# Attention with a ring of four PSUM banks, three banks of scores, and value groups two at a time

## The diff under test

PSUM has eight banks: before, four for scores, three for the ring and one for the accumulated output; now three, four and one. Scores go round the three banks by the number of the tile. Slots 0 to 7 are issued two at a time after pairs 4, 7, 10 and 13, slots 8 and 9 together at the start of the next chunk, and slot 10 alone after its pair 2, as before. The blocks of maxima are dealt anew over the pairs.

```diff
-BANKS = 3
+BANKS = 4
+SBANKS = 3
...
-        S, A, O = pst("scores", [128, 4, CH]), pst("ring", [128, BANKS, CH]), pst("out_acc", [128, CH])
+        S, A, O = pst("scores", [128, SBANKS, CH]), pst("ring", [128, BANKS, CH]), pst("out_acc", [128, CH])
...
-        slot_at = {3: (0,), 4: (1,), 6: (2,), 7: (3,), 9: (4,), 10: (5,), 12: (6,), 14: (7,), 15: (8,)}
-        slot_late = {0: (9,), 2: (10,)}
-        peaks = (3, 1, 3, 3, 4, 1, 3, 2, 1, 4, 3, 0, 3, 1)
+        slot_at = {4: (0, 1), 7: (2, 3), 10: (4, 5), 13: (6, 7)}
+        slot_late = {0: (8, 9), 2: (10,)}
+        peaks = (3, 3, 3, 2, 3, 2, 2, 3, 1, 3, 3, 0, 3, 1)
...
-                            nc.scalar.activation(P[:, j % NP, k, :], S[:, 2 * (j % 2) + k, :], ACT.Exp,
+                            nc.scalar.activation(P[:, j % NP, k, :], S[:, (2 * j + k) % SBANKS, :], ACT.Exp,
...
-                pe.wait_ge(exp_done, exf.next())
                 e = 2 * j + i
-                m = nc.tensor.matmul(S[:, 2 * (j % 2) + i, :], KS[h % 2][0:98, e * 128:(e + 1) * 128], QS[h % 2][0:98, cols(c)], start=True, stop=True)
+                pe.wait_ge(exp_done, ex.value(e - SBANKS + 1 if e >= ET % SBANKS else e - ET % SBANKS + 1))
+                m = nc.tensor.matmul(S[:, e % SBANKS, :], KS[h % 2][0:98, e * 128:(e + 1) * 128], QS[h % 2][0:98, cols(c)], start=True, stop=True)
```

More of the change, by code:

```diff
@@ L383, in _ @@
         def _(dve):
-            for s, k in ((ring_free[0], 1), (ring_free[1], 1), (ring_free[2], 1), (exp_done, 4), (pv_done, 2 * SLOTS), (sum_done, ADDS), (o_copied, 1), (primed, 1)):
+            for s, k in (*[(f, 1) for f in ring_free], (exp_done, 4), (pv_done, 2 * SLOTS), (sum_done, ADDS), (o_copied, 1), (primed, 1)):
                 nc.vector.memset(M4[:, 0:1], 0.0).then_inc(s, k)
@@ L537, in _ @@
             xb, vr, mc, mrd, rc = Tally(), Tally(), Tally(), Tally(), RingCount()
-            exf, ex, sm, oc = Tally(), Tally(4), Tally(ADDS), Tally(1)
+            ex, sm, oc = Tally(4), Tally(ADDS), Tally(1)
             def room(lay, what, counted=True):
@@ L643, in chunk @@
                     sm.n += ADDS
-                heads(pe, chunk, lambda h: rc.per([lays[h, 1, more]]) + [(mc, 1), (mrd, 1), (exf, ET), (ex, ET), (sm, ADDS), (oc, 1)])
+                heads(pe, chunk, lambda h: rc.per([lays[h, 1, more]]) + [(mc, 1), (mrd, 1), (ex, ET), (sm, ADDS), (oc, 1)])
                 for k in range(SLOTS - sum(len(x) for x in slot_late.values()), SLOTS):
@@ L664, in _ @@
             rc.advance(prologue)
-            batches(pe, batch, rc.per(batch_lays) + [(xb, 1), (vr, 1), (mc, CHUNKS), (mrd, CHUNKS), (exf, ET * CHUNKS), (ex, ET * CHUNKS),
+            batches(pe, batch, rc.per(batch_lays) + [(xb, 1), (vr, 1), (mc, CHUNKS), (mrd, CHUNKS), (ex, ET * CHUNKS),
                                 (sm, ADDS * CHUNKS), (oc, CHUNKS)])
```

## The program it belongs to

```python
xn = group_norm(x, gn_w, gn_b)                       # (4, 128, 64, 64)
q, k, v = qkv(xn)                                    # 4 heads of 32 channels, 4096 tokens
attn = einsum('bhcd,bhce->bhde', q, k) * C ** (-0.5)
attn = softmax(attn, axis=-1)                        # over 4096 keys
out = einsum('bhde,bhce->bhcd', attn, v)
out = einsum('oc,bchw->bohw', proj_w, out) + proj_b
return out + xn
```

## The kernel as it stood

| what | value |
| --- | --- |
| time, median of 3 | 6381.86 us |
| profiled execution, its time / span | 6382.09 / 6380.2 us |
| whole span: PE, DVE, ACT, POOL busy | 90, 82, 68, 78% |
| granted TensorE clock over the span | 0.965 |
| 2000 to 2500 us: PE busy | 471.75 of 500 us |
| 2000 to 2500 us: DVE, ACT, POOL busy | 383.91, 367.28, 423.77 us |
| 2000 to 2500 us: granted clock | 0.98 |

### Profiler output for the unedited kernel

One profiled execution on the slowest core, in us unless ns is written; L12 is line 12 of the kernel. 1 busy time (PEld: TensorE's weight loads), 2 busy tenths in 40 slices (PEclk: granted clock), 3 DMA queues, 4 the chain that ended last, 5 costly groups with the idle time before them and its releaser, 6 DMA issues. The chain is left out here.

```text
span 6380.2 us, 97770 instructions
## 1 busy us (share of the span) xinstructions
PE 5726.3 (90%) x24940; PEld 1842.9 (29%) x24940; DVE 5240.8 (82%) x6585; ACT 4349.7 (68%) x6882; POOL 4956.1 (78%) x3376
## 2 busy tenths in 40 slices
PE   5999999999999999999999999868888888888878
PEld 2222222222222222222222222223333333333335
DVE  7777777777777777777777777559999999999986
ACT  3777766777767677777677777666666666666633
POOL 2888887888888888888788888627877877877851
PEclk8999999999999999999999999979999999999989
DMA  1000000000000000000000000014444444444421
GB/s 64 0 1 1 0 1 1 1 1 0 1 1 0 2 0 1 1 0 1 1 0 1 0 0 1 4 54 141 143 141 145 143 142 143 142 144 141 146 77 53
DMA packets 80501, 293.39 MB, mean 46 GB/s; under 512 B 6725, under 2 KB 8560, under 8 KB 79728
## 3 DMA queue, kind: packets, MB, share of 16 engines
q1 hardware_dynamic: 78988, 289.68, 13.2%
q10 hardware_dynamic: 1252, 0.64, 0.0%
HBM read 279.81 MB, written 10.49 MB: 45 GB/s over the span
## 5 line engine op out<-in xcount | busy, mean ns | idle before, releaser
L373 POOL TENSOR_TENSOR prob_sums<-prob_sums,probs 128x512 f32<-128x512 f32 x2560 | 3255.4, 1272 | 534.8 <-ACT probs L511 358.0
L511 ACT ACTIVATE probs<-scores,qk_scale 128x512 f32<-128x512 f32 x4096 | 2497.6, 690 | 985.3 <-PE scores L572 961.0
L401 DVE TENSOR_REDUCE block_max<-ring 128x1 f32<-128x512 f32 x4096 | 2602.8, 685 | 620.9 <-PE ring L551 611.6
L551 PE MATMUL ring<-k_stack,q_stack 96*128 96x512 f16 x4096 | 1570.1, 389 | 124.7 <-DVE k_stack L412 82.1
L1204 POOL TENSOR_TENSOR l_state_c<-l_state,l_bc_rows 128x1024 f32<-128x1024 f32 x512 | 1203.7, 2360 | 401.3 <-DVE l_state L1166 396.5
L585 PE MATMUL out_acc<-probs,v_tiles 128*32 128x512 f32 x8192 | 1478.9, 606 | 38.6 <-POOL prob_sums L373 30.1
L572 PE MATMUL scores<-q_stack,k_stack 98*128 (+1 forms) x4096 | 1404.5, 384 | 39.4 <-DVE q_stack L422 22.1
L586 PE MATMUL out_acc<-probs,ones_sq 128*1 128x512 f32 x2560 | 1308.1, 592 | 0.0
L1166 DVE TENSOR_TENSOR_SCAN l_state<-l_decay,l_h_in 128x1024 f32<-128x1024 f32 x512 | 1170.1, 2285 | 16.6
L984 PE MATMUL l_y_acc<-l_state_c,l_ident 128*128 128x512 f32 x2048 | 1023.2, 634 | 178.4 <-POOL l_state_c L1204 178.3
L1096 ACT ACTIVATE l_decay<-l_delta,l_A 128x504 f32<-128x504 f32 x1024 | 669.7, 706 | 377.4 <-DVE l_state L1166 229.4
(11 more groups left out here) (220 smaller groups left out, 3956.0 us busy)
## 6 DMA issues: line engine op xcount, KB each, us to landing
l_bc_rows<-l_bc_dram SPq DMA_DIRECT2D x256, 1024.0 KB, 5.1
x_all<-in_x SPq DMA_DIRECT2D x4, 2048.0 KB, 15.0
out<-out_tile SPq DMA_DIRECT2D x32, 256.0 KB, 2.0
l_bc_dram<-l_bc_rank SPq DMA_DIRECT2D x32, 64.0 KB, 4.9
conv_wt<-in_l_wt SPq DMA_DIRECT2D x1, 576.0 KB, 22.6
conv_wr<-in_l_wr SPq DMA_DIRECT2D x1, 576.0 KB, 3.6
qk_w<-in_qk_w ACTq DMA_DIRECT2D x1, 256.0 KB
l_w_in<-in_l_w_in SPq DMA_DIRECT2D x1, 256.0 KB
```

The source lines that it names most:

```text
L373: nc.gpsimd.tensor_tensor(PA[:, q, :], src(0) if i == 0 else PA[:, q, :], src(e), ALU.add).then_inc(sum_done, 1)
L401: nc.vector.reduce_max(M8[:, n % DT, n // DT:n // DT + 1], bank, AX.X).then_inc(free, 1)
L511: nc.scalar.activation(P[:, j % NP, k, :], S[:, 2 * (j % 2) + k, :], ACT.Exp, scale=t.qk_scale[:, 1:2]).then_inc(exp_done, 1)
L551: m = nc.tensor.matmul(bank, QS[nh % 2][0:96, bass.ds(nc_ * CH + (n % DT) * 128, 128)], KS[nh % 2][0:96, (n // DT) * CH:(n // DT + 1) * CH ...
```

## On the chip

Change in run time: +0.26%.

The kernel after the change takes 6400.36 us (median of 6 runs, 6388.3 to 6409.53), the kernel before 6383.45 us (6 runs, 6375.63 to 6385.74): ratio 1.0026, 95% interval 1.0015 to 1.0037. It is slower by about 17 us, where 126 us less had been forecast. The profiled execution took 6391.44 us (span 6389.6 us, mean granted clock 0.971), with TensorE busy for 88 per cent of the span (90 before).

What follows compares the result with a forecast made beforehand. TensorE was taken to bound the attention stage. From 6382 us, less 113 for fewer narrow-tile visits, less 128 for the ring, plus 115 for the scores, came about 6256; predicted 6260 us, between 6160 and 6370.

Steps and rivals of the forecast that it cites:

- TensorE sets the pace: Attention stage, some 4000 us: TensorE bounds it, 94 per cent busy against 77 to 85 for GpSimd, VectorE and ScalarE.
- Fewer visits to the narrow tiles: TensorE's value matmuls: ten visits a chunk become six, 0.22 us each, over 128 chunks: 113 us less.
- The fourth ring bank: Blocks' late starts on TensorE, about 1.9 us a chunk: a fourth bank and more even blocks recover about half, 128 us.
- The scores' price with three banks: Scores waiting for ScalarE's exponentials, as at pairs 14 and 15: 0.9 us a chunk, 115 us more.
- The strongest way to the other side: TensorE stalls 0.5 us more after each of five double groups, ring waits stay: 320 us lost against 113 gained, near 6590.
- a milder form: A weaker version of TensorE's stalls after the double groups from the lost score bank, ending near 6420 us.
- the double groups starve ScalarE whatever its banks: Rival from the experiments, for ScalarE and GpSimd: moving the reciprocal would give 6340 to 6400 us; no chance given.
- the reciprocal's place costs time in any order: Rival from the experiments, on ScalarE: the same move in the kernel before would give 6240 to 6300 us; no chance given.

## Review

### Why the prediction was wrong

The main cause: ScalarE's reciprocal of the sums (a logarithm and an exponential, 1.3 us together) stands between the exponentials of pairs 5 and 6, soon after a double group (two slots issued together) that has left ScalarE without work, and with three score banks instead of four TensorE cannot run past it. It stands idle for 1.35 us in front of score 15 (the second of pair 7), which takes the bank of tile 12. With the sums' matmul and the reciprocal one pair earlier, where ScalarE waits for TensorE anyway, and nothing else changed, the kernel took 6258.84 us instead of 6400.36; with the matmul alone moved, 6398.25. So the reciprocal's place was worth about 140 us, and that is more than the change brings once it is moved: 123 us (1.9 per cent) less than the 6382.17 us of the kernel before on the same chip. The wait needs the banks and the order together: with the new order and four score banks score 15 came without idle time, and with the old order and three banks the wait behind the reciprocal was 0.21 us. In neither of these two did the time fall (6435.82 and 6401.72 us), since other waits took its place. The orders differ in the blocks' places as well as in the double groups; which of the two makes 1.35 us out of 0.21 was not separated.

Point by point:

- **TensorE sets the pace: held, but its busy share said little.** An engine whose removed time only turns to idle time could be the wrong one. It was not: taking one wait of 1.35 us from it gave 141.5 / 128 = 1.1 us a chunk back. But its busy time fell by 112 us in 4000 while the program grew by 17 us. The Trainium skill, page "Perfetto Trace Analysis", section "Identifying the Most-Contended Engine", says that the matmuls' busy share is a poor measure of how near a kernel is to its limit, since they are pipelined; the trace agrees that it misleads: starts that lie 0.37 us apart, where 0.22 is the free pace, count as busy too (a block behind a score, in the run of the new order with the old banks). (The prediction read ScalarE's share as 77 per cent at least; by the table it is 367.28 of 500 us, 73. No term of its sum rests on that.)
- **Fewer visits to the narrow tiles, ten in a chunk before and six after, each entry and exit at 0.22 us, so 4 x 0.22 us a chunk, 113 us less: the distances agree, but no run isolates the term.** Slots in twos take 1.85 us from the first one's start to the next matmul's, not 2 x 0.99 = 1.98; the other 0.09 of each visit lies ahead of its start. The Trainium skill, page "TensorEngine Tiling (Array Packing)", section "Key Properties", says that a change of the tiling mode drains TensorE; the trace is in keeping with it, at about 0.22 us for entry and exit together.
- **The fourth ring bank, half of 1.9 us of late starts a chunk, 128 us less: near, but only inferred, and the half was a guess.** The weight loads' wait for VectorE fell from 343.8 to 146.4 us in 2000. If each idle microsecond in front of a score costs one, then 244 (next point) less 113 less the 17 measured leaves 114 us for the ring and the smaller waits together. No run isolates this term: with the old order, four ring banks and three score banks the kernel took 6401.72 us; with the new order and the old banks 6435.82. Each half alone loses.
- **The scores' price with three banks, 0.9 us a chunk, 115 us: this step failed, on size.** The mechanism was named, that the fourth of four scores in a row must wait and that ScalarE's other work would be felt sooner, but the 0.9 was worked out from no row. Measured were 0.35 us in front of the fourth of four scores, 0.33 us behind the split of the next head's projections and 1.35 us behind the reciprocal, 2.04 us in a chunk that has all three and 1.9 us in the mean (232.4 us in 122 chunks): 232.4 / 122 x 128 = 244 us. The excess of 129 us is most of the error (6400 - 6256 = 144); since the ring's term was got as what is left, this closeness is no separate proof, and the 141.5 us that moving the reciprocal gave back are. It could have been estimated from the old trace, in which two exponentials take 1.27 us and the two steps of the reciprocal 0.59 and 0.63:

```profile
2026.28 1.27 ACT L511 ACTIVATE probs<-scores,qk_scale 128x512 f32<-128x512 f32 x2 [2.24 <-PE scores L572]
2027.57 0.59 ACT L497 ACTIVATE recip_rows<-ring 32x512 f32<-32x512 f32 x1
2028.19 0.63 ACT L499 ACTIVATE recip_rows<-recip_rows 32x512 f32<-32x512 f32 x1
```

ScalarE reaches the end of tile 12 after two exponentials, the reciprocal and one more exponential, about 3.1 us, and starts some 0.4 us after score 10 does. TensorE needs about 10 x 0.22 = 2.2 us for the five scores 10 to 14 and their blocks after the sums' matmul. The estimate is a wait of about 1.3 us.
- **The strongest way to the other side** was a lost score bank that stalls TensorE by 0.5 us after each of the five double groups, 2.5 us a chunk, while the ring's waits stay: 6590 us, and about 6420 in a milder form, to which the 6400 came near. The direction was right, and 1.9 us a chunk is not far from 2.5. But two thirds of the stall is in one place and belongs to the reciprocal rather than to the groups as such, and the ring's waits did fall.

The rivals: that the double groups starve ScalarE whatever its banks would have left the time where it was when only the place of the reciprocal changed, and it fell by 141.5 us. That the reciprocal's place costs time in any order falls too: the same move in the kernel before took 6419.02 us, 0.6 per cent more. What the two smaller waits, of 0.33 and 0.35 us, would bring if they were removed was not tried.

### What to carry to other kernels

When a buffer between two engines loses a bank, go through the consumer's program and list everything that it does besides draining that buffer: each such piece of work longer than the banks left can cover can become a wait of the producer, and the producer's order matters: with the double group ahead of it, and the blocks dealt anew, the reciprocal made 1.35 us of wait, in the old order 0.21. Price each piece from the old trace by its own duration, less what the producer can still do in the banks that are left, and not by a mean over the stage: the split of 2.0 us cost 0.33 us in the new order and 1.19 in the old one with three banks. And when the producer's work is put into longer groups, move the consumer's other work into the time in which it then has nothing to drain.

### What I had not expected of the hardware

A narrow group that follows another one directly starts 0.86 us after it (the difference of 1.85 us for two groups and 0.99 for one, each up to the start of the next matmul). A matmul over the whole array in f32, with the same columns, took the same 0.86 us in the kernel before, so the narrow tiles cost nothing extra among themselves. And the bank split is tight on both sides: three score banks and four ring banks in the old order lost 0.3 per cent (6401.72 us), four and three in the new order 0.9 (6435.82 us), while three and four in the new order with the reciprocal moved gained 1.9 (6258.84 us).
